# Small constant products on TensorE between the tiles of two gather passes, and later score terms in the first

### What does this kernel compute?

```python
# layer 0, per head (two heads of 128 columns)
h = node_feats @ W
e = jnp.exp(-leaky_relu(s_l[src] + s_r[dst], 0.2))
row_sum = segment_sum(e, src)
h_prime = segment_sum(e[:, None] * h[dst], src)
...
# layer 1
red = segment_sum(h[edge_src] + relvectors[edge_rel], edge_dst)
...
# layer 2 (one head, 256 columns)
scores = h_src @ a_s + h_tgt @ a_t
ex = exp(scores - segment_max(scores, tgt)[tgt])
agg = segment_sum(h_src * (ex / segment_sum(ex, tgt)[tgt])[:, None], tgt)
...
# layer 3: two transformer convolutions with per-edge attributes
```

### What was edited?

`keep_awake(bank, n)` issues n fp32 products of the 128x128 identity with itself, 128 columns each, into a bank that nothing reads. In the first pass there are two behind each tile's product, and their bank is the sixth of the ring, which becomes one of five. The score terms of group g+1 move from ahead of group g's products to behind the fifth of them. In the third pass there are four for every step of two tiles: one ahead of and one behind the place of the score terms, and one behind each tile's product. They wait for nothing. The second pass and the two attention passes are as they were.

```diff
-        WIN = 6
+        WIN = 5
+
+        def keep_awake(bank, n):
+
+            for _ in range(n):
+                nc.tensor.matmul(PS[bank][:, 0:P], ident[:, :], ident[:, :], start=True, stop=True)
...
                         for g in range(NH):
-                            if g + 1 < NH:
-                                terms(g + 1)
                             pe.wait_ge(oh_ready, g + 1)
                             for u in range(HB):
+                                if u == WIN and g + 1 < NH:
+                                    terms(g + 1)
                                 t = g * HB + u
                                 pe.wait_ge(rows_ready, t + 1)
                                 if t >= WIN:
                                     pe.wait_ge(added, t - WIN + 1)
                                 nc.tensor.matmul(PS[t % WIN][:, 0:F + 2], oh[:, g % 2, u, :], grow[:, t % RA, :], start=True, stop=True).then_inc(products, 1)
+                                keep_awake(WIN, 2)
...
                                 if 1 <= b <= NBT:
                                     sm.pe(pe, b - 1, j, sums_done, min(NH, 2 * b))
+                                keep_awake(6, 1)
                                 g = 2 * b + j // 4
                                 if j % 4 == 2 and g < NH:
                                     terms(g)
+                                keep_awake(6, 1)
...
                                         nc.tensor.matmul(PS[2 + t % WIN2][:, 0:F + 1], oh[:, t // HB % 2, t % HB, :], grow[:, t % R2, 0:F + 1],
                                                          start=True, stop=True).then_inc(products, 1)
+                                        keep_awake(6, 1)
```

### What did one profiled run look like?

How to read it: one execution, slowest core, us unless ns; L and a number is a source line. 1 busy time by engine, 2 the same in 40 slices (tenths; PEclk the granted TensorE clock), 3 DMA queues, 4 the chain that set the end, 5 groups by cost and what they waited for, 6 DMA issues and landing times. The chain is left out here.

```text
span 4248.9 us, 53055 instructions
## 1 busy us (share of the span) xinstructions
PE 3161.1 (74%) x11623; PEld 2154.3 (51%) x11623; DVE 2812.5 (66%) x7125; ACT 2086.0 (49%) x6027; POOL 2779.8 (65%) x2236
## 2 busy tenths in 40 slices
PE   5666663777777547877758788888888788888884
PEld 4444442444444335555534566666654466666662
DVE  4556557554553556666664788888876488888886
ACT  3444443111111223333342687888771388888875
POOL 4777772777771037777711888888860688888881
PEclk7777776899897766666669899999988899999996
DMA  4645444677774034444425999999974999999993
GB/s 139 130 122 129 125 117 131 211 225 220 222 218 102 19 94 126 125 124 125 114 42 165 187 192 191 193 191 191 190 120 141 197 188 193 190 192 190 192 174 85
DMA packets 379283, 661.07 MB, mean 156 GB/s; under 512 B 59314, under 2 KB 161699, under 8 KB 378980
## 3 DMA queue, kind: packets, MB, share of 16 engines
q0 software_dynamic: 190208, 406.78, 50.0%
q1 hardware_dynamic: 184660, 247.08, 18.5%
q10 hardware_dynamic: 4112, 3.83, 0.3%
HBM read 582.15 MB, written 75.33 MB: 155 GB/s over the span
## 5 line engine op out<-in xcount | busy, mean ns | idle before, releaser
L1694 POOL DMA_INDIRECT t_kv<-kv_tab,srcT x880 | 1408.3, 1600 | 392.7 <-issue 257.2
L1879 PE MATMUL bank<-t_kv,t_oh 128*128 128x260 f32 x1760 | 538.4, 423 | 97.0 <-ACT t_oh L1819 57.8
L1305 POOL DMA_INDIRECT grow<-h_tab,srcT x440 | 448.5, 1019 | 221.5 <-issue 95.3
L477 POOL DMA_INDIRECT grow<-h_tab,srcT x440 | 445.9, 1013 | 165.2 <-issue 92.9
L774 POOL DMA_INDIRECT grow<-x_tab,srcT x440 | 441.1, 1003 | 153.5 <-issue 93.3
L1851 PE MATMUL bank<-we,t_aT 128*128 128x256 f32 x1760 | 515.6, 420 | 17.3 <-DMA t_aT<-attrT_tab 16.8
L1862 PE MATMUL bank<-H,t_ohT 128*128 x1760 | 501.7, 411 | 22.6 <-DVE t_ks L1725 22.4
L1838 ACT ACTIVATE t_kv<-t_kv 128x64 f32<-128x64 f32 x1760 | 461.6, 333 | 0.2 <-DVE t_kv L1741 0.2
L1765 DVE TENSOR_TENSOR acc<-acc,bank 128x260 f32 x880 | 369.1, 419 | 112.8 <-DVE acc L1765 85.1
L1879 PEld LDWEIGHTS bank<-t_kv,t_oh 128*128 128x128 f32 x1760 | 305.7, 201 | 266.6 <-ACT t_oh L1819 114.5
L1432 PE MATMUL bank<-grow,oh 128*128 128x257 f32 x880 | 381.5, 586 | 53.0 <-ACT grow L1401 53.0
(11 more groups left out here) (398 smaller groups left out, 5002.2 us busy)
## 6 DMA issues: line engine op xcount, KB each, us to landing
t_aT<-attrT_tab SPq DMA_DIRECT2D x110, 512.0 KB, 7.0
lob<-lo_tab SPq DMA_DIRECT2D x110, 256.0 KB
arow<-in_edge_attr SPq DMA_DIRECT2D x440, 64.0 KB
attrT_tab<-aT SPq DMA_DIRECT2D x55, 512.0 KB
t_lob<-lo_tab SPq DMA_DIRECT2D x110, 256.0 KB
grow<-h_tab,srcT POOLq DMA_INDIRECT x880, 2.8
t_kv<-kv_tab,srcT POOLq DMA_INDIRECT x880, 7.1
kv_tab<-kv SPq DMA_DIRECT2D x8, 1290.0 KB, 5.2
```

The costliest lines, as they stand in the source:

```text
L477: nc.gpsimd.indirect_dma_start(out=grow[:, t % RA, :], out_offset=None, in_=h_tab, in_offset=bass.IndirectOffsetOnAxis(ap=srcT[:, t:t + 1] ...
L1305: nc.gpsimd.indirect_dma_start(out=grow[:, t % R2, :], out_offset=None, in_=h2_tab, in_offset=bass.IndirectOffsetOnAxis(ap=srcT[:, t:t + 1 ...
L1694: nc.gpsimd.indirect_dma_start(out=kv[:, t % UB, :], out_offset=None, in_=kv_tab, in_offset=bass.IndirectOffsetOnAxis(ap=srcT[:, t:t + 1], ...
L1879: nc.tensor.matmul(PS[4 + t % WIN3][:, 0:LHW], oh[:, t // HB % 2, t % HB, :], kv[:, t % UB, F:KVW], start=True, stop=True).then_inc(produc ...
```

### What were the times without the change?

| | before |
|---|---|
| profiled execution's own time | 4250.98 us |
| its span | 4248.9 us, 53055 instructions |
| mean granted TensorE clock | 0.823 |
| TensorE matmul busy | 3161.1 us (74%), 11623 instructions |
| TensorE weight loads | 2154.3 us (51%) |
| VectorE busy | 2812.5 us (66%) |
| ScalarE busy | 2086.0 us (49%) |
| GpSimd busy | 2779.8 us (65%) |
| bytes by the gathers' queue | 406.78 MB, 50.0% of 16 engines' span |

### What did the forecast say?

GpSimd's gathers, one per 1.30 us, were taken to bound the changed passes. With these unchanged and clock gain cancelling small products in the tails, net 0 give or take 10 us gave 4245 us, range 4222 to 4285.

### Did it help?

The kernel needs nearly the same time, 0.34% more.

The changed kernel takes 4263.36 us (median of 16 runs, 4245.56 to 4269.63) against 4247.08 us for the one before (17 runs, 4239.49 to 4257.9): a ratio of 1.0034, 95% interval 1.0024 to 1.0044. By the ratio it is slower by about 14 us; the two medians themselves lie 16.3 us apart. The predicted likeliest time was 4245 us and the likeliest case (0.45) was a change of less than 0.2%; what came, slower by over 0.2%, had 0.30. The range 4222 to 4285 us holds the measured time. The profiled execution took 4264.72 us.

A forecast was written before the change was run, and what follows sets the result against it.

The forecast's parts named there:

- the sum: Both passes stay at GpSimd's pace; in the tails clock gain and small products cancel: net 0, give or take 10 us.
- TensorE falling behind in the third pass: Third pass: no room for softmax waits, 0.1 us lost per tile, ring of 40 fills, 44 us more, 4288 us; slower: 0.30.
- GpSimd's gathers bound the passes, and a faster TensorE can't shorten them: First and third pass: 440 gathers at 1.30 us make 572 us of either; only the tails are open to TensorE.
- TensorE has room for the small products if the clock rises: Per tile, TensorE needs about 1.04 us in the first pass and 1.2 in the third, both under 1.30.
- The later score terms leave the logits waiting for the gathers, so they cost nothing: Moved score terms: a group's logits still wait for its gathers, so the move costs nothing.
- In the tails the higher clock gives back as much as the small products take: Behind the last gather of both passes: higher clock returns about 0.4 us per product, small products take as much.

### Why the prediction missed the 14 us, and what cost them

**The main cause.** The change costs about 14 us (0.34%; 4263.36 against 4247.08 us), and 9.8 of the 13.7 us between the two profiled spans are in the first pass, in an interplay of its two halves. The small products put into TensorE's queue lengthen the way to the score terms, which now stand behind five tiles of a group. VectorE starts a group's logits, and everything behind them, by TensorE's pace instead of by the landing of the gathers. That alone explains no longer pass, since TensorE still keeps up with the gathers; it moves the moment at which VectorE makes its one-hots, and more of GpSimd's gathers then fall into them and are held up: 6.7 of the 9.8 us are gathers that took longer themselves, the other 3.1 are the tail. Each half by itself is free in that pass: with the late terms and no small products anywhere the kernel took as long as before (ratio 0.9998), and with all small products but the terms ahead again the first pass's gathers took 576.9 us and the whole kernel only 1.0013 of the time before, against 1.0034 for the whole change and 1.0015 with the third pass changed alone. The other 3.2 us are the tail of the third pass, where TensorE has to get through small products at half clock behind a wait.

**The range held, the sum did not.** The forecast was a net of 0, give or take 10 us, and 14 us are outside of that. The range reached 40 us up for the sake of another way, TensorE falling behind in the third pass, and the slowdown did not come by it. That the range holds the time is luck in part.

**"GpSimd's gathers bound the passes, and a faster TensorE can't shorten them": right.** The clock rose from 0.74 to 0.92 in the first pass and from 0.65 to 1.00 in the third, and GpSimd issued 375 gathers in 500 us instead of 378, and 301 in 400 us as before.

**"TensorE has room for the small products if the clock rises": right as a sum of busy time.** With the terms 1.04 us per tile had been added up for the first pass and 1.2 for the third. TensorE was busy 382.55 us for 375 gathers, 1.02 us each, and 335.75 us for 301, 1.12 us each. At full clock a product and its two small ones take 0.88 us (414.83 to 415.71 us below). The timeline of the changed kernel's first pass (start, us, engine, line, records, idle before and who ended it):

```profile
414.83 0.60 PE L630 MATMUL bank<-grow,oh 128*128 128x258 f32 x2
415.26 0.61 PE L454 MATMUL bank<-ident 128*128 128x128 f32 x4
415.71 0.60 PE L630 MATMUL bank<-grow,oh 128*128 128x258 f32 x2
...
430.49 0.34 PE L616 MATMUL bank<-s_bf,ohT 128*128 x8
```

**"The later score terms leave the logits waiting for the gathers, so they cost nothing": this is the step that failed.** It looked at the terms alone and left out the ten small products that now stand ahead of them. In 500 us of the first pass the logits waited 105.5 us for gathers before and 15.8 us after; instead they waited 82.8 us for the terms. One group's logits to the next, in the changed kernel (`L543`):

```profile
431.28 0.18 DVE L543 TENSOR_TENSOR z<-z,grow 128x16 f32<-128x16 f32 x1 [0.20 <-DVE z L540]
...
440.80 0.17 DVE L543 TENSOR_TENSOR z<-z,grow 128x16 f32<-128x16 f32 x1 [0.19 <-DVE z L540]
...
451.98 0.18 DVE L543 TENSOR_TENSOR z<-z,grow 128x16 f32<-128x16 f32 x1 [0.20 <-DVE z L540]
...
461.50 0.18 DVE L543 TENSOR_TENSOR z<-z,grow 128x16 f32<-128x16 f32 x1 [0.19 <-DVE z L540]
```

The cycles are 9.52, 11.18 and 9.52 us, and 35 of the pass's 54 are within 0.1 us of one or the other: a loop of terms, logits, weights, additions and products that TensorE closes. It is 9.5 us at full clock. TensorE waits some 2 us in each cycle for the weights and for VectorE's additions, and where the granted clock halves behind such a wait, the cycle is 11.2 us. It does not behind each of them. Here such a stretch begins:

```profile
421.71 0.83 PE L630 MATMUL bank<-grow,oh 128*128 128x258 f32 x2 [2.13 <-DVE acc L554]
422.34 1.06 PE L454 MATMUL bank<-ident 128*128 128x128 f32 x4
423.19 1.07 PE L630 MATMUL bank<-grow,oh 128*128 128x258 f32 x2
```

Product to product it is 1.71 us at half clock (423.19 to 424.90 us, where the next one starts) against 0.88 at full.

This loop takes 10.2 us on average, less than eight gathers, and still it holds the logits for most of the pass. That shows in how far the logits of a group start behind the issue of its last gather, 2 to 3 us where nothing delays them. Twice they fall some 10 us back, at the fifth group (a wait for gathered rows, 8 us in the changed kernel) and around the 28th. In the kernel before the 11.2 us of the fifth group are 3.0 at the ninth. In the changed one they are 11.4 at the sixth and 3.1 only at the 18th, then again 11.2 at the 31st and 3.3 at the 46th, and all that time the logits start by the loop. With the terms ahead again 11.9 us at the fifth group are 2.6 at the 12th.

**What the prediction did not have at all: a gather is held up while VectorE makes one-hots.** A gather takes 0.95 us, and 0.30 us pass before the next. It takes more where it meets the comparison `L532` (before `L527`), which reads and writes 128 x 1024 fp32 elements. Changed kernel:

```profile
508.12 0.95 POOL L482 DMA_INDIRECT grow<-h_tab,srcT  x1 [0.30 <-PE bank L630]
508.71 0.62 DVE L529 TENSOR_SCALAR ohT<-lob,iota_p 128x1024 bf16<-128x1024 bf16 x1
509.25 1.21 DVE L532 TENSOR_TENSOR oh<-iota_n,dlocT 128x1024 f32<-128x1024 f32 x1
509.38 1.89 POOL L482 DMA_INDIRECT grow<-h_tab,srcT  x1 [0.30 <-issue]
511.57 0.95 POOL L482 DMA_INDIRECT grow<-h_tab,srcT  x1 [0.30 <-PE bank L630]
```

and the kernel before, where the comparison started ahead of the gather by 0.61 us instead of 0.13:

```profile
504.52 1.22 DVE L527 TENSOR_TENSOR oh<-iota_n,dlocT 128x1024 f32<-128x1024 f32 x1
505.13 1.43 POOL L477 DMA_INDIRECT grow<-h_tab,srcT  x1 [0.30 <-issue]
```

A gather that starts 0.13 us into the comparison costs 0.94 us more, one that starts 0.61 us into it 0.48 us more. The later the gather starts, the less is left of the comparison to sit out: both end 0.81 to 0.82 us behind its end (510.46 and 511.27 us; 505.74 and 506.56 us).

The Trainium skill, page "SBUF — State Buffer", section "SBUF: two separate sides", says that VectorE and GpSimd share one pair of ports which one of them holds for a whole instruction, also where VectorE's instruction has two inputs in SBUF and GpSimd's reads SBUF. By that rule such a comparison (two inputs in SBUF) and such a gather (it reads its indices there) exclude each other, and the timings above agree with it for a gather that starts behind the comparison. The other way round the traces show less than that: a gather into which a comparison starts 0.4 to 0.7 us after its own start takes its 0.95 us all the same.

With the one-hots of the first pass left out from the third group on, its gathers averaged 957 ns instead of 1029 and took 557.4 us from first to last instead of 585.4: that operation, and nothing of TensorE's, makes nearly all of the stretching. Added up over the 440 records, the time beyond 0.95 us is 30.0 us in the kernel before, 36.8 in the changed one and 5.5 without the one-hots, while the gaps between gathers sum to 133.7 us in the first two. So the 6.7 us by which the first pass's gathers became longer lie inside the gathers and not in waits. By a count in the traces, gathers of the first pass that took over 0.9 us more than the usual 0.95 us were 16, 19, 11 and 11 in the four kernels whose logits wait for gathers (before, late terms without small products, third pass changed alone, terms ahead again), and 23, 30 and 24 in the three whose logits wait for terms (the changed one, first pass changed alone, no small products in the tails). Their gathers took 576.6 to 580.7 us against 584.6 to 589.7 us.

What a comparison costs depends on the moment at which VectorE gets to it. `L529`, its step just ahead of the comparison, takes 0.48 us. Where it starts 0.45 to 0.7 us into a gather it mostly takes longer and ends at one and the same moment, some 0.25 us behind that gather's end (0.62 us above, to 509.33 against 509.07 us), and the comparison then starts 0.13 us ahead of the next gather, as above: 94 of 113 such cases in the seven kernels that make their one-hots went so. In the changed kernel `L529` began 0.45 to 0.85 us behind the start of a gather in 28 of 54 groups, against 15 before; such a group cost its gathers 0.93 us on average (0.96 before), any other 0.42 (0.40). The four kernels whose logits wait for gathers had 12 to 22 such groups, the three others 26 to 31.

**What stays open.** Why a loop at TensorE's pace brings VectorE there more often was not settled. Each of these figures is of one profile, and the second pass, the same in all kernels, had 570.1 to 579.5 us; the sorting of the first pass into two sets is without overlap, but only the timed ratios (1.0013 and 1.0034, intervals apart) carry it.

**"In the tails the higher clock gives back as much as the small products take": wrong by 3 us in each, for the most part because the clock was not high behind the tail's wait.** The sizes were right: at full clock a product takes 0.43 us instead of 0.86 and its two small ones take 0.45 (414.83, 415.26, 415.71 us above). Behind the last gather nothing paces the pass but its own chain, and there a long wait of TensorE was followed by half clock. The changed kernel's third pass, 12 us behind its last gather:

```profile
2156.75 1.23 PE L1440 MATMUL bank<-grow,oh 128*128 128x257 f32 x2 [4.27 <-ACT grow L1407]
...
2157.77 0.64 PE L454 MATMUL bank<-ident 128*128 128x128 f32 x2
```

After 4.27 us idle a product takes 1.23 us and one small product 0.64 us, where two of them took 0.61 us above. The stretch from this wait to one softmax step of TensorE (`L1221`, before `L1215`), and from there to the last addition, the kernel before first:

```profile
2144.59:2158.52 13.93, 11.37 (x33) 7.75 (x33) 9.46 (x27) 6.05 (x15) 0.00 (x0) 0.67 0.00 1
2158.52:2176.10 17.58, 14.75 (x43) 9.62 (x43) 11.21 (x33) 6.21 (x16) 0.00 (x0) 0.71 0.00 0
```

```profile
2156.75:2174.02 17.27, 16.41 (x76) 14.35 (x76) 9.45 (x27) 6.06 (x15) 0.00 (x0) 0.72 0.00 1
2174.02:2191.70 17.68, 17.48 (x116) 16.05 (x117) 11.13 (x33) 6.21 (x16) 0.00 (x0) 1.00 0.00 1
```

Behind the wait the clock is about what it was (0.72 against 0.67) and the small products cost 3.3 us. In the rest it is 1.00 against 0.71, and there they cost nothing (17.68 against 17.58 us), as the prediction has it. In the first pass 2.2 of its tail's 3.1 us lie behind such a wait too: from the wait's end to the last addition it is 11.3 us (657.50 to 668.8) against 9.1 (650.36 to 659.5). VectorE's additions waited 11.3 us for TensorE in that tail and 7.6 us in the same one of the kernel before. Without small products in the last 24 and 40 tiles the tails were 19.0 and 43.3 us again (19.3 and 43.5 before, 22.4 and 46.7 with them), and the ratio was 1.0023 instead of 1.0034.

**The way to the other side that was named, TensorE falling behind in the third pass until the ring fills: did not happen.** No wait of GpSimd for a slot was longer than 0.3 us, and the third pass's gathers took 581.2 us before and after. With the third pass changed alone the kernel was slower by 0.15% (0.04 to 0.26%), of which its tail shows 2.6 us; the rest is within the interval.

**The reserve was thinner than the busy time said.** With the one-hots of the first pass left out the gathers gained 28 us over the changed kernel's and 21 us over those before, and the kernel took as long as the one before (ratio 1.0, 0.999 to 1.001): the last addition then came 37.4 us behind the last gather instead of 22.4. The loop at 9.5 or 11.2 us per group, with small products, is only just faster than eight gathers with their stretching (585.4 / 439 x 8 = 10.7 us) and no faster than eight without it (557.4 / 439 x 8 = 10.2 us), so there the two delays of the logits were never won back.

### What carries over to other kernels?

Raising TensorE's clock with work of no use can pay only where TensorE ends the waits; first count what paces the stretch (here one gather per 1.3 us, at a clock of 0.65 as at 1.00), and see whether that count can change at all. Filler work in an in-order queue costs by what stands behind it: ahead of a small product on which another engine's next step hangs, ten fillers made a new pace for the group, and in a tail, behind a wait, they ran at half clock on the path to the end. When an engine sets the pace with no slack, ask what else can stretch its own instructions, and when it happens: moving another engine's work in time can cost though every wait looks as short as before.

### What did the runs show of the hardware that was not expected?

An indirect gather of GpSimd that starts just behind the beginning of a 1.2 us VectorE comparison (two fp32 inputs in SBUF, 128 x 1024) takes 1.89 us instead of 0.95, without any wait in the records: the loss is inside the gather's own busy time. It ends 0.81 to 0.82 us behind the end of the comparison. Over a pass of 440 gathers and 55 such comparisons, leaving the comparisons out took the mean gather from 1029 to 957 ns. In the third pass TensorE was busy 314.05 of 400 us at a granted clock of 0.65 before the change, and 335.75 us at 1.00 with the small products in between. One wait of 2.13 us was followed by half clock (product to product 1.71 us instead of 0.88), while behind one of 2.05 us, at 432.89 us of the same trace, the next small product started 0.51 us after the product, at full clock.
